# Spectrum evictions in pairs of units, and GpSimd's map additions behind the next image's statistics

### What is the reference?

```python
bias = x @ bias_w.T + bias_b
xf = jnp.fft.rfftn(xb, axes=(1, 2), norm='ortho')
xr, xi = (xf.real, xf.imag)
r1 = relu(_block_mul(xr, w1[0]) - _block_mul(xi, w1[1]) + b1[0])
i1 = relu(_block_mul(xr, w1[1]) + _block_mul(xi, w1[0]) + b1[1])
r2 = _block_mul(r1, w2[0]) - _block_mul(i1, w2[1]) + b2[0]
i2 = _block_mul(r2, w2[1]) + _block_mul(i1, w2[0]) + b2[1]
out = jnp.fft.irfftn(lax.complex(r2, i2), s=(H, W), axes=(1, 2), norm='ortho')
...
x = x + conv(_gn(x))    # conv returns out + bias
```

### What does the change do?

`spectrum_sum` takes units 0 and 1, 4 and 5, 6 and 7 in one operation (2, 3 and 8 alone), `r_high` and `r_low` take pairs from 0 to 7 and unit 8 alone. The short units are computed in full height, so the fourth slot of the height transform is multiplied too and one memset goes. In `p4` the third bias group lies before item 7 rather than before item 6, and `c2_rho(0)` starts after seven rho items and waits for the eighth between its halves. GpSimd's `add_map(b)` waits for all 23 statistics steps of image b + 1. The spectrum units keep their banks.

```diff
--- before.py
+++ after.py
@@ -313,7 +313,9 @@
 
         def spec_bank(u):
 
-            return (*c_bank, y_bank[0], *b_bank[0:2], *c_bank)[u]
+            return banks[SPEC_BANKS[u]]
+
+        SPEC_BANKS = (5, 6, 7, 0, 2, 3, 5, 6, 7)
 
         p1_bank = (y_bank[1], b_bank[2])
 
@@ -432,7 +434,7 @@
             yield biasraw[3:128:4, :, :], bias_wt[288:384, :].rearrange("(i b) n -> i b n", b=3)
 
         N_W1, N_B1, N_W2, N_BIAS, N_SHIFT = (len(list(loads())) for loads in (w1_loads, b1_loads, w2_loads, bias_loads, shift_loads))
-        N_ZERO = 6
+        N_ZERO = 5
         WIDTH_COLS = TAB["width"][1]
 
         def place(part, t):
@@ -650,7 +652,7 @@
                     pe.wait_ge(zl_ready, 9 * b + 8)
                 for of, w in ((0, 0), (0, 1), (1, 0)):
                     for t in (3, 0, 1, 2):
-                        for slot in range(3 if t == 3 else 4):
+                        for slot in range(4):
                             rows = slice(32 * slot, 32 * slot + 32)
                             last = mm(spec_bank(4 * half + slot)[32 * t:32 * t + 32, 0:CH], height[rows, w, 0, rows],
                                       z[rows, of, 4 * half + t, :], of == 0 and w == 0, of == 1, skip_group_check=True)
@@ -668,8 +670,8 @@
 
 
                 for j in range(8):
-                    if j in (2, 4, 6):
-                        gi = j // 2 - 1
+                    if j in (2, 4, 7):
+                        gi = {2: 0, 4: 1, 7: 2}[j]
                         if more:
                             c2_bias(b, p, gi, more, first)
                         elif gi:
@@ -742,6 +744,9 @@
                     pe.wait_ge(w2_ready, 2)
                 bank = g_bank(gi, more)
                 for half in range(2):
+                    if gi == 0 and half == 1:
+                        pe.wait_ge(rhoh_ready, 8 * b + 8)
+                        pe.wait_ge(rhol_ready, 8 * b + 8)
                     for slot, tile, k in ((0, 0, 0), (1, 1, 0), (2, 1, 1), (3, 2, 1)):
                         columns = block_columns(bank, 2 * half + k)
                         for of, w in ((0, 0), (0, 1), (1, 0)):
@@ -777,8 +782,8 @@
                     if not more and m > 2:
                         c2_bias(b, p, 0, more, first, cts=[m - 3])
                 p4(b, p, more, first)
-                pe.wait_ge(rhoh_ready, 8 * b + 8)
-                pe.wait_ge(rhol_ready, 8 * b + 8)
+                pe.wait_ge(rhoh_ready, 8 * b + 7)
+                pe.wait_ge(rhol_ready, 8 * b + 7)
                 for gi in range(8):
                     if gi >= 3:
                         c2_bias(b, p, gi, more, first)
@@ -851,11 +856,8 @@
 
             pool.wait_ge(added_ready, 6)
             for b in range(BATCHES):
-                pool.wait_ge(rhol_ready, 8 * b + 8)
-                if b == 0:
-                    add_map(0)
-                if b + 1 < BATCHES:
-                    add_map(b + 1)
+                pool.wait_ge(dve_step, NSTEP * min(b + 2, BATCHES))
+                add_map(b)
 
 
         @block.scalar
@@ -891,10 +893,9 @@
                 act.wait_ge(g_prod, 8 * b + gi + 1)
                 nc.scalar.activation(g[:, 0, gi, :], g_bank(gi, more)[:, 0:CH], ACT.Copy, scale=G_EVAC).then_inc(gh_ready, 1)
 
-            def r_high(b, u):
-                rows = BC if u in SHORT_UNITS else 128
-                act.wait_ge(spec_sum, 9 * b + u + 1)
-                nc.scalar.activation(r[0:rows, 0, u, :], rsum[0:rows, u, :], ACT.Relu).then_inc(rh_ready, 1)
+            def r_high(b, u, n=2):
+                act.wait_ge(spec_sum, 9 * b + u + n)
+                nc.scalar.activation(r[:, 0, u:u + n, :], rsum[:, u:u + n, :], ACT.Relu).then_inc(rh_ready, n)
 
             def weight_high(dst, src, scale, ready):
 
@@ -905,13 +906,16 @@
                 for u in range(9):
                     act.wait_ge(z_prod, 9 * b + u + 1)
                     nc.scalar.activation(z[:, 0, u, :], b_bank[u % 3][:, 0:CH], ACT.Copy, scale=Z_EVAC).then_inc(zh_ready, 1)
-                    if u >= 6:
-                        r_high(b, u - 6)
+                    if u == 8:
+                        r_high(b, 0)
 
                 for m in range(Y_ITEMS):
                     if more:
                         y_copy(b + 1, m)
-                    r_high(b, m + 3)
+                    if m in (0, 2, 4):
+                        r_high(b, m + 2)
+                    if m == 5:
+                        r_high(b, 8, 1)
                     if first and m == 2:
                         act.wait_ge(s2_ready, 1)
                         weight_high(*bias_parts, bias_ready)
@@ -1053,18 +1057,18 @@
                 low(y[p][:, 1, ct, :, :].rearrange(flat), yraw[:, ct, :, :].rearrange(flat), rstd[:, ct:ct + 1],
                     y[p][:, 0, ct, :, :].rearrange(flat)).then_inc(yl_ready, 1)
 
-            def spectrum_sum(b, u):
-                rows = BC if u in SHORT_UNITS else 128
-                dve.wait_ge(spec_prod, 9 * b + u + 1)
-                nc.vector.scalar_tensor_tensor(out=rsum[0:rows, u, :], in0=spec_bank(u)[0:rows, 0:CH], scalar=H_EVAC,
-                                               in1=b1s[0:rows, u // 4, :], op0=ALU.mult, op1=ALU.add).then_inc(spec_sum, 1)
-
-            def r_low(b, u):
-                rows = BC if u in SHORT_UNITS else 128
-                dve.wait_ge(spec_sum, 9 * b + u + 1)
-                dve.wait_ge(rh_ready, 9 * b + u + 1)
-                nc.vector.scalar_tensor_tensor(out=r[0:rows, 1, u, :], in0=rsum[0:rows, u, :], scalar=0.0, in1=r[0:rows, 0, u, :],
-                                               op0=ALU.max, op1=ALU.subtract).then_inc(rl_ready, 1)
+            def spectrum_sum(b, u, n=1):
+                dve.wait_ge(spec_prod, 9 * b + u + n)
+                at = SPEC_BANKS[u]
+                nc.vector.scalar_tensor_tensor(out=rsum[:, u:u + n, :], in0=psum[:, at:at + n, 0:CH], scalar=H_EVAC,
+                                               in1=b1s[:, u // 4:u // 4 + 1, :].to_broadcast([128, n, CH]),
+                                               op0=ALU.mult, op1=ALU.add).then_inc(spec_sum, n)
+
+            def r_low(b, u, n=2):
+                dve.wait_ge(spec_sum, 9 * b + u + n)
+                dve.wait_ge(rh_ready, 9 * b + u + n)
+                nc.vector.scalar_tensor_tensor(out=r[:, 1, u:u + n, :], in0=rsum[:, u:u + n, :], scalar=0.0, in1=r[:, 0, u:u + n, :],
+                                               op0=ALU.max, op1=ALU.subtract).then_inc(rl_ready, n)
 
             def g_low(b, gi, more):
 
@@ -1096,22 +1100,23 @@
                         largest_bias()
                     if first and u == 4:
                         scale_b1()
-                    if u >= 5:
+                    if u == 6:
+                        spectrum_sum(b, 0, 2)
+                    if u > 6:
                         spectrum_sum(b, u - 5)
 
-                for u in range(4):
-                    r_low(b, u)
-                spectrum_sum(b, 4)
-                spectrum_sum(b, 5)
+                r_low(b, 0)
+                r_low(b, 2)
+                spectrum_sum(b, 4, 2)
                 if first:
                     second_scales()
-                for u in range(6, 9):
-                    spectrum_sum(b, u)
-                    r_low(b, u - 2)
-                    if first and u == 7:
-                        bias_low(*bias_parts, bias_ready)
-                r_low(b, 7)
-                r_low(b, 8)
+                spectrum_sum(b, 6, 2)
+                r_low(b, 4)
+                if first:
+                    bias_low(*bias_parts, bias_ready)
+                spectrum_sum(b, 8)
+                r_low(b, 6)
+                r_low(b, 8, 1)
                 if first:
                     weight_low(*w2_parts, w2_ready)
 
@@ -1150,8 +1155,7 @@
                     add_x(b, p, t)
 
             nc.vector.memset(w1raw[:, :, :, :], 0.0).then_inc(w1_zeroed, 1)
-            for a in (w2real[:, :, :, :], w2f[:, :, :, :], rhoX[:, :, :, :, :], extreme[:, :], sumsq[:, :, :],
-                      r[96:128, :, 3:8:4, :]):
+            for a in (w2real[:, :, :, :], w2f[:, :, :, :], rhoX[:, :, :, :, :], extreme[:, :], sumsq[:, :, :]):
                 nc.vector.memset(a, 0.0).then_inc(zeroed, 1)
 
             nc.vector.memset(qv[:, :], 0.0).then_inc(o_ready, 8)
```

### What did one profiled run look like?

How to read it: one execution, slowest core, us unless ns; L and a number is a source line. 1 busy time by engine, 2 the same in 40 slices (tenths; PEclk the granted TensorE clock), 3 DMA queues, 4 the chain that set the end, 5 groups by cost and what they waited for, 6 DMA issues and landing times.

```text
span 457.6 us, 19262 instructions
## 1 busy us (share of the span) xinstructions
PE 400.7 (88%) x8530; PEld 355.4 (78%) x8530; DVE 344.6 (75%) x768; ACT 227.7 (50%) x504; POOL 66.5 (15%) x72
## 2 busy tenths in 40 slices
PE   4529778899899998999899998999899998995896
PEld 4418667787788988988788988988788887984794
DVE  3676988887797788868688788768787778769324
ACT  2632765326644476427643566437642575435320
POOL 0000007600060005100150006000240007000000
PEclk9758999999999999999999999999999999998899
DMA  6770000053001700052001700151002600130003
GB/s 212 212 210 0 4 1 4 2 184 130 3 5 36 278 4 4 26 178 112 4 4 50 265 4 4 35 208 73 5 3 94 221 3 4 37 140 1 4 4 138
DMA packets 12566, 33.22 MB, mean 73 GB/s; under 512 B 4994, under 2 KB 6692, under 8 KB 12484
## 3 DMA queue, kind: packets, MB, share of 16 engines
q1 hardware_dynamic: 12484, 32.00, 20.1%
HBM read 16.26 MB, written 12.58 MB: 63 GB/s over the span
## 4 chain that ended last, share of the span: by engine, by line
PE 62%; DVE 22%; issue 4%; SPq 4%; ACT 4%; DMA 2%; DVEq 0%
PE bank L552 62%; DVE r L1066 2%; DMA bias_all<-in_bias_b 2%; DVE rsum L1059 2%; DVE xs L1006 2%; DVE xs L1008 2%; DVE z L991 2%; DVE xs L1004 1%; DVE dev L1022 1%; DVE dev L1024 1%; SPq L511 1%; DVE sX L1020 1%; SPq L506 1%; DVE rho L991 1%; DVE g L1073 1%
## 5 line engine op out<-in xcount | busy, mean ns | idle before, releaser
L552 PE MATMUL bank<-biasw,y 128*64 128x384 f16 x1152 | 112.5, 339 | 4.5 <-DVE g L1073 4.4
L552 PEld LDWEIGHTS bank<-biasw,y 128*64 128x64 f16 x1152 | 94.2, 196 | 7.8 <-issue 5.2
L552 PE MATMUL bank<-w2s,rho 128*64 128x96 f16 x3072 | 83.9, 208 | 0.2 <-issue 0.2
L552 PEld LDWEIGHTS bank<-w2s,rho 128*64 128x64 f16 x3072 | 80.8, 109 | 3.6 <-issue 2.8
L907 ACT ACTIVATE z<-bank 128x384 f16<-128x384 f32 x72 | 35.2, 489 | 65.7 <-PE bank L552 65.0
L552 PE MATMUL bank<-w1R,y 128*128 128x192 f16 (+3 forms) x768 | 59.6, 228 | 1.6 <-issue 1.1
L552 PE MATMUL bank<-tab,x_sb 128*128 128x128 f32 x384 | 52.5, 290 | 9.6 <-DMA x_sb<-in_x 5.8
L991 DVE SCALAR_TENSOR_TENSOR z<-bank,z 128x384 f16<-128x384 f32 x72 | 40.0, 557 | 26.3 <-ACT z L907 25.9
L552 PEld LDWEIGHTS bank<-tab,x_sb 128*128 128x128 f32 x384 | 48.2, 201 | 14.3 <-issue 8.0
L892 ACT ACTIVATE g<-bank 128x384 f16<-128x384 f32 x64 | 31.0, 484 | 55.8 <-PE bank L552 55.7
L991 DVE SCALAR_TENSOR_TENSOR rho<-bank,rho 128x256 f16<-128x256 f32 (+2 forms) x128 | 40.1, 364 | 23.8 <-ACT rho L925 15.4
(11 more groups left out here) (104 smaller groups left out, 464.4 us busy)
## 6 DMA issues: line engine op xcount, KB each, us to landing
x_sb<-in_x SPq DMA_DIRECT2D x16, 768.0 KB, 6.8
out<-o_sb SPq DMA_DIRECT2D x14, 768.0 KB, 3.5
y<-y SPq DMA_DIRECT2D x24, 128.0 KB, 2.8
out<-o_sb SPq DMA_DIRECT2D x8, 192.0 KB, 1.9
tab<-in_tab SPq DMA_DIRECT2D x1, 672.0 KB, 5.8
o_sb<-in_bias_wt SPq DMA_DIRECT2D x4, 144.0 KB, 2.8
b1s<-in_b1h SPq DMA_DIRECT2D x1, 384.0 KB, 5.0
tab<-in_tab SPq DMA_DIRECT2D x1, 291.5 KB, 2.7
```

Source lines behind the costliest of these rows:

```text
L552: return nc.tensor.matmul(o, lhsT, rhs, start=start, stop=stop, **kw)
```

### What were the times without the change?

| what | before |
|---|---|
| median of 3 runs | 462.18 us (461.31 to 462.39) |
| profiled execution | 459.74 us, span 457.6 us |
| TensorE busy | 400.7 us (88%) |
| VectorE busy | 344.6 us (75%) |
| ScalarE busy | 227.7 us (50%) |
| GpSimd busy | 66.5 us (15%) |
| L1059 `spectrum_sum` | 72 x 546 ns |
| L897 `r_high` | 72 x 519 ns |
| L1066 `r_low` | 72 x 548 ns |
| GpSimd's additions in the image that starts its z stage near 200 us | 227.50 to 235.61 us |

### What was expected?

TensorE was taken to bound the kernel (88% busy), so only its idle time could be won. The terms summed to 12 + 7 - 4 = 15 us, of which 12 were kept: 450 us, range 445 to 457.

### Faster or slower?

The edit saved 3.5% of the run time.

The changed kernel takes 445.36 us (median of 4 runs, 445.04 to 446.56); the kernel before, run beside it, 461.88 us. The ratio is 0.9647, with a 95% interval of 0.9625 to 0.967: 16.5 us or 3.5% faster.

The account below looks back on a forecast made before the run.

Parts of the forecast that it names:

- 12 us for the map additions: VectorE's statistics: with GpSimd's map addition behind them, TensorE's waits for `qv` (7.6 us) and `g` (4.4 us) nearly all vanish.
- 7 us for the order: Ahead of `c2_rho(0)`: 36 of its multiplications before the second wait fill 0.9 us of each 1.26 us hole, 7 us in all.
- 4 us lost to pairing: Third rho item: ScalarE's pairs end the last `r_high` and `r_low` about 0.5 us later in each image, 4 us lost.
- 3 us held back: Off the 15 us sum: 12 us kept, since filled holes tend to expose the next wait.
- 0.1 to 0.15 us of fixed cost saved per pair: VectorE and ScalarE: pairing takes 0.1 to 0.15 us of fixed cost off each pair, but the last units come later.
- GpSimd's addition, 8.2 us, should end before the residual sum: Map addition moved behind the statistics: takes 8.2 us and should still end before the residual sum at 246.68 us.
- The way to the other side: Y low parts and GpSimd block each other, `x_shifted` late: 2 us per image, spectrum chain 1.5 us; about 466 us; slower 0.07.

### Why was the prediction right?

The forecast was 450 us, range 445 to 457, from 12 us for the map additions, 7 us for TensorE's order, 4 us lost to pairing, and 3 us held back for waits that filled holes expose. Measured: 445.36 us against 461.88 us, ratio 0.9647. The direction and the range held, the range by 0.4 us; the terms held to different degrees, and it was in part luck that their errors cancelled: the map additions brought 1.3 us less than forecast, the order 1.2 us more, and pairing cost 0.9 to 2.6 us less. The forecast came out 4.6 us too high mostly by the 3 us held back.

**The main cause** is that GpSimd's map additions no longer run beside VectorE's group statistics, which frees the chain on which TensorE waited twice. With this part alone the kernel took 450.46 us beside 461.15 us, 10.7 us less. TensorE's new order came second: on top of the moved map additions it brought 8.2 us more, and pairing took 1.4 to 3.1 us back. A 128x192 operation with both inputs in SBUF took 1.04 us beside the map additions, as long as one of GpSimd's operations (1.04 us), and 0.35 us without them; one of 128x3 took 0.92 us and 0.16 us. A reduction of the same size, with one input, took 0.35 us in both. The Trainium skill, "SBUF — State Buffer", section "SBUF: two separate sides", says that VectorE and GpSimd take turns on a shared port pair under an exclusive lock, which an operation of VectorE with two SBUF inputs needs too against a GpSimd operation that reads SBUF; these times agree.

**12 us for the map additions, as the sum of TensorE's waits for `qv` and `g`.** Close to the 10.7 us measured for this part alone, but the way to it was off. I read 7.6 us for `qv` as nearly all recoverable, and 3.7 us of it was a wait ahead of the first image that stayed in every kernel. What made up for it was that the stretch from `c2_rho` to `variance` fell by 1.12 us per image (8.51 to 7.39 us), more than the 0.84 us of idle time that TensorE's rows showed (TensorE's busy time in it fell too, from 7.66 to 7.39 us), and that the first image, with two maps in a row, gained 3.7 us.

**7 us for the order, added as a term of its own.** The size was near and the independence was not. With the order changed alone the kernel took 459.77 us, 1.4 us under before and within the uncertainty of no change: the 1.3 us that each image gained ahead of `c2_rho(0)` were lost again behind it, for the most part as a longer wait for `g` (11.0 us in all instead of 4.4 us). With the map additions moved as well it took 442.24 us, 8.2 us under the map additions alone. Per image that is 1.32 us won before `c2_rho`, where 0.9 us had been forecast, and 0.29 us given back behind it (7.39 to 7.68 us). The prediction summed the two as if each paid by itself; the sum came out only because both were made.

**4 us lost to pairing, at the third rho item.** The sign was right, the size was 1.4 to 3.1 us, and the place was wrong. The 0.29 us that the prediction took for a wait of TensorE at that item was idle time of its weight loads alone, with nothing waited for: in the kernel before its multiplications went on 0.03 us after the bias group, and after the change 0.13 us after it. With the pairs alone the kernel took 462.77 us, ratio 1.0049 (1.0021 to 1.0077); without them the other two parts took 442.24 us, and the whole change 445.36 us in another session. At the rho items little moved: the last `r_low` ended 1.9 us after the first rho item instead of 1.8 us. The cost sits earlier. VectorE's paired sum stands ahead of the low parts of the last z units, the low part of unit 8 comes 0.20 us later against TensorE's list, and the p1 item that needs its bank starts that much later; with a few hundredths at a p1 copy this lengthens each image by 0.24 to 0.27 us. The stops of TensorE for which the profile names no cause add little to the difference: 4.6 us in all in the whole change, 4.0 us without the pairs. With the six extra multiplications per image taken out from the second image on, two of these stops were 0.26 and 0.17 us long in the one trace instead of 2.0 and 1.7 us, but the timed runs stayed at the ratio of the whole change (0.9649 and 0.9647); whether those multiplications cost anything by moving the stops is open.

**0.1 to 0.15 us of fixed cost saved per pair.** As busy time this is there: 0.95 us for a pair of `r_low` against two of 0.55 us. As elapsed time it is not, since four single ones that stood ready took 1.95 us before, 0.49 us each. A pair saved next to nothing here where the engine had its next operation waiting.

**GpSimd's addition, 8.2 us, should end before the residual sum.** That was wrong. It took 10.7 us (230.65 to 241.31 us) and overlapped the first residual additions at 238.45 us. No wait of VectorE for it shows in the trace: each residual addition needs one tile only, and the tiles went in order.

**The way to the other side (about 466 us)**, that the y low parts and GpSimd block each other: they do. The y low parts went from 1.28 to 1.61 us in the mean and GpSimd's operation from 1.04 to 1.37 us. But the stretch from `variance` to the next z stage, which needs those parts, did not grow (15.08 us before, 15.05 us after). The last y low part of the image ended 5.3 us ahead of that z stage, where it had ended 6.2 us ahead before: the 0.9 us came out of room that was there. It would need a chain with less room to cost anything. How the 2 us per image and 1.5 us named for this case made 466 us was not set out.

**3 us held back for the next wait.** None came: once both holes were filled, TensorE ran from `c2_rho(0)` to the next z stage with no stop of over 0.03 us but one of 0.11 to 0.12 us per image, for `rhoX`.

### What carries over to other kernels?

Where two waits of the bounding engine hang on one chain of another engine, their idle times are not two terms: filling the first alone moves the wait to the second, and shortening the chain is what pays. Before adding up such terms, ask of each what ends the next wait behind it. Merging operations on engines that do not bound the kernel gained nothing here and cost 1.4 to 3.1 us, through the coarser steps by which others got their inputs; and operations that stood ready back to back (0.49 us each, against a mean of 0.55 us) left a merged one little to save (0.95 us for two).

### What did the runs show of the hardware that had not been expected?

TensorE stopped for 0.1 to 2.0 us in "issue" (waits for which the profile shows no cause), mostly in z unit 8 and the matmuls just behind it, with no semaphore to wait for. The place is fixed in the instruction list: all stops of over 0.8 us in the seven traces lie behind 1,347 multiplications, behind 3,484 or 3,485, 5,621 or 5,623, and 6,625 or 6,628, whatever instruction stands there. So unit 8's last matmul of the second image waited in the kernel before (0.88 us) and in the one with both other parts (1.76 us). The length is not fixed, not even between two kernels with the same TensorE list: with the map additions alone moved the same stop took 1.76 us. In the busy shares by stretch of the fourth image of the whole change (TensorE, weight loads, VectorE, ScalarE, GpSimd, then clock, DMA share and GB/s) the hole follows directly on the load of the next image:

```profile
199.00:201.70 2.70, 2.70 (x72) 2.46 (x65) 1.42 (x3) 0.98 (x2) 0.00 (x0) 1.00 0.79 327
201.70:203.70 2.00, 0.06 (x3) 0.00 (x0) 1.43 (x3) 0.00 (x0) 0.00 (x0) 1.00 0.00 0
```

Part 3 of its page shows instructions coming in by DMA, 68 packets and 1.11 MB, so 16 KB each:

```profile
q8 instruction: 68, 1.11, 1.1%
```

Their times tie the stops to them: in the seven traces TensorE stops 30 times for over 0.1 us in "issue", and every one of these stops ends 2.2 to 2.6 us after such a packet began (this one at 203.73 us, the packet from 201.5 to 202.5 us), while a packet comes only every 6.5 us in the mean (68 in 443.8 us).

The Trainium skill, "Runtime: NRT & Kernel Launch", in its section on instruction fetch mechanics, says that an engine's instructions come in blocks of 16 KiB (256 instructions), which agrees with the packets' size, and that crossing into the next is mostly hidden. Here it was not, in three images of eight in the whole change. What makes the packet come late at these places is open. The likely story is that unit 8 and the height transform use up a block of short instructions faster than the next one arrives behind 1.5 MB of input; that the load delays the fetch was not tried.
